# First attention: second query tile first, three of four turned units copied by ScalarE; expert tiles: first weights fetched by DMA

### What does this kernel compute?

```
# layer 0 attention
kv_c = rms_norm(x @ W_kv) * g_kv;  q_c = x @ W_q
q = concat([heads(q_c @ W_qdec), rope(heads(q_c @ W_qrope))])
k = concat([heads(kv_c @ W_kdec), rope(heads(x @ W_krope))])
v = heads(kv_c @ W_vdec)
out = softmax(causal(q @ k.T / sqrt(40))) @ v;  out @ W_o
# layer 1 experts
for i in range(E):
    wi = w_flat[:, i:i + 1]
    h = relu(einsum('nd,hd->nh', x_flat * wi, w1[i]) + b1[i])
    y = einsum('nh,dh->nd', h, w2[i]) + b2[i]
    out = where(wi > 0, y, out)
x = layernorm(x + ...)
```

### Which lines change?

- The first attention takes its two quads of the second query tile first, then the one of the first tile; everything that follows a tile (gathering, denominators, residual, moments) takes tile e ^ 1.
- Its rotary steps go q, q, k, k, q, q, k, k instead of four q, then four k, and the scores of the first quad wait for four of the eight sums, those of the second quad for all.
- Its turned units 0, 1 and 2 are copied by ScalarE, unit 3 by VectorE (before: 0 and 2 by ScalarE, 1 and 3 by VectorE).
- In the expert tiles GpSimd's copy of the tile's first weights (SBUF to SBUF) is replaced by a DMA from DRAM, issued by SyncE, into four buffers instead of three; the loads of token groups are woven between them.

```diff
-        self.units = [(0, heads, P) for heads in early] + [(1, heads, SEQ) for heads in late]
+        early, late = [(0, heads, P) for heads in early], [(1, heads, SEQ) for heads in late]
+        self.units = late + early if late_first else early + late
+        self.late_first = late_first
-        self.first_late = len(early) // 4
+        self.second = len(late if late_first else early) // 4
...
-        return "act" if j % 2 == 0 or (self.thin and q % self.quads == 0 and j == 1) else "dve"
+        return "act" if j % 2 == 0 or (j == 1 and (self.late_first or (self.thin and q % self.quads == 0))) else "dve"
...
+        def tile_of(e):
+            return e ^ 1 if hd.late_first else e
...
+                steps.wait_q_and_k(pe, S, 2 * i + b, q)
                 if q == 0:
-                    steps.wait_q_and_k(pe, S, 2 * i + b)
...
-        self.kinds = ["rms", "cq", "ck"] + ["q"] * 4 + ["k"] * 4 + ["v"]
+        self.kinds = ["rms", "cq", "ck"] + ["q", "q", "k", "k"] * 2 + ["v"]
...
-    def wait_q_and_k(self, pe, S, seq):
-        pe.wait_ge(S["k_ready"], seq + 1 + CREDIT)
-        pe.wait_ge(S["rope_added"], 8 * (seq + 1) + CREDIT)
-        pe.wait_ge(S[self.out_of(1)], self.nth_out(seq, 1) + CREDIT)
+    def wait_q_and_k(self, pe, S, seq, q):
+        if q == 0:
+            pe.wait_ge(S["k_ready"], seq + 1 + CREDIT)
+            pe.wait_ge(S["rope_added"], 8 * seq + 4 + CREDIT)
+            pe.wait_ge(S[self.out_of(1)], self.nth_out(seq, 1) + CREDIT)
+        if q == 1:
+            pe.wait_ge(S["rope_added"], 8 * seq + 8 + CREDIT)
...
-            w1 = [sb(f"w1{i}", [P, BANK]) for i in range(3)]
+            w1 = [sb(f"w1{i}", [P, BANK]) for i in range(4)]
+            w1_in = [sem(f"w1_in{i}") for i in range(4)]
...
-                for G in range(GROUPS):
-                    if G >= 3:
-                        sp.wait_ge(summed, 4 * (G - 2) + CREDIT)
+                def load(G):
                     rows = x_sorted[G * BANK:(G + 1) * BANK, :].rearrange("(t p) d -> p t d", p=P)
                     sp.dma_start(xin[G % 3][:, :, :], rows).then_inc(loaded[G % 3], 16)
+                load(0)
+                for n in range(NT):
+                    if n >= 4:
+                        sp.wait_ge(h_mm, n - 3 + CREDIT)
+                    e = expert(sp, n)
+                    sp.dma_start(w1[n % 4][:, :], core.dram["l1_w1"][:, bass.ds(e * BANK, BANK)]).then_inc(w1_in[n % 4], 16)
+                    if n < 2:
+                        load(n + 1)
+                    elif n >= 7 and n % 4 == 3 and n // 4 + 2 < GROUPS:
+                        sp.wait_ge(summed, n - 3 + CREDIT)
+                        load(n // 4 + 2)
...
-                    for n in behind(0):
-                        if n >= 3:
-                            pool.wait_ge(h_mm, n - 2 + CREDIT)
-                        e = expert(pool, n)
-                        pool.tensor_copy(w1[n % 3][:, :], w("l1_w1")[:, bass.ds(e * BANK, BANK)]).then_inc(w1_copied, 1)
...
-                        pe.wait_ge(w1_copied, n + 1 + CREDIT)
+                        pe.wait_ge(w1_in[n % 4], 16 * (n // 4 + 1) + CREDIT)
```

More of the change, by code:

```diff
@@ L523, with __init__ @@
     H = 16
-    def __init__(self, dv, per, early, late, place, column):
+    def __init__(self, dv, per, early, late, place, column, late_first=False):
         self.dv, self.per, self.place, self.column = dv, per, place, column
@@ L573 @@
     place=lambda h: (h % 4 * 32, 32, h // 4, h // 4),
-    column=lambda h: (h // 8, h % 4, h // 4 % 2))
+    column=lambda h: (h // 8, h % 4, h // 4 % 2),
+    late_first=True)
 L1_HEADS = Narrow(
@@ L677, in end_of @@
         def end_of(e):
-            return (e // 2) * NQ + (hd.first_late - 1, NQ - 1)[e % 2]
+            return (e // 2) * NQ + (hd.second - 1, NQ - 1)[e % 2]
         def all_quads(eng, slot):
@@ L786, in values @@
                     pe.wait_ge(S[steps.out_of(NS - 1)], total(i, 2 * per_lane, (s // NQ + 1) * per_lane) + CREDIT)
-                if q in (0, hd.first_late):
-                    pe.wait_ge(S["gathered"], total(i, 4, s // NQ * 2 + qt) + CREDIT)
+                if q in (0, hd.second):
+                    pe.wait_ge(S["gathered"], total(i, 4, s // NQ * 2 + (q > 0)) + CREDIT)
                 nb = kw // P
@@ L921, in residual @@
                 dve.wait_ge(S["projected"], 4 * i + e + 1 + CREDIT)
-                epilogue.dve(dve, core, B, S, i, e, x_tile(4 * i + e), YB[:, 0:DM])
+                epilogue.dve(dve, core, B, S, i, e, x_tile(4 * i + tile_of(e)), YB[:, 0:DM])
             def tile_stats(i, e):
@@ L928, in tile_stats @@
                 carry_waits(core, dve)
-                dve.bn_stats(B["stat"][:, :], x_tile(t)).then_inc(S["stats"], 1)
+                dve.bn_stats(B["stat"][:, :], x_tile(4 * i + tile_of(e))).then_inc(S["stats"], 1)
             def tile_aggregate(i, e):
@@ L935, in tile_aggregate @@
                 carry_waits(core, dve)
-                dve.bn_aggr(B["mv"][:, e % 4, :], B["stat"][:, :]).then_inc(S["aggregated"], 1)
+                dve.bn_aggr(B["mv"][:, tile_of(e) % 4, :], B["stat"][:, :]).then_inc(S["aggregated"], 1)
             def keep_moments(i, e):
@@ L1202, in alloc @@
         B["tt"] = [sb(f"tt{i}", [P, 2, SEQ]) for i in range(2)]
-    def wait_q_and_k(self, pe, S, seq):
+    def wait_q_and_k(self, pe, S, seq, q):
+        if q:
+            return
         pe.wait_ge(S["k_ready"], seq + 1 + CREDIT)
@@ L1313, in alloc, with chunk @@
         S["diagonal"] = sem("diagonal")
+    def chunk(self, j):
+        return self.kinds[:j].count(self.kinds[j])
     def copy_x(self, pool, core, B, S, b, seq):
@@ L1337, in pe @@
             return mm
-        c = self.rank(j) % 4 * P
+        c = self.chunk(j) * P
         w = F["q"][:, P + c:P + c + P] if kind == "q" else weight(core, 0, "l0_wkrope")[:, c:c + P]
@@ L1370, in pool @@
             pool.wait_ge(S[self.out_of(j)], self.nth_out(seq, j) + CREDIT)
-            r = self.rank(j)
-            tt = B["tt"][r % 2]
+            tt = B["tt"][self.rank(j) % 2]
             dst = B["q"][b] if kind == "q" else B["kx"][b]
-            pool.tensor_tensor(dst[:, r % 4, :], tt[:, 0, :], tt[:, 1, :], ALU.add).then_inc(S["rope_added"], 1)
+            pool.tensor_tensor(dst[:, self.chunk(j), :], tt[:, 0, :], tt[:, 1, :], ALU.add).then_inc(S["rope_added"], 1)
 def l1_attention(core, ctx, next_weights=()):
@@ L1819, in l1_ffn @@
             y_loaded = [sem(f"y_loaded{i}") for i in range(TILES // 4)]
-            (eps_set, gated, x_turned, x_out, w1_copied, h_mm, hidden, down, biased, summed, stats, moments, std_out, rstd_out,
+            (eps_set, gated, x_turned, x_out, h_mm, hidden, down, biased, summed, stats, moments, std_out, rstd_out,
              y_ready, turned) = [sem(s) for s in (
-                 "eps_set", "gated", "x_turned", "x_out", "w1_copied", "h_mm", "hidden", "down", "biased", "summed", "stats",
+                 "eps_set", "gated", "x_turned", "x_out", "h_mm", "hidden", "down", "biased", "summed", "stats",
                  "moments", "std_out", "rstd_out", "y_ready", "turned")]
@@ L1886, in slot @@
                         for c in range(4):
-                            mm = pe.matmul(HB[n % 2][:, c * P:(c + 1) * P], w1[n % 3][:, c * P:(c + 1) * P], xT[n % 2][:, :],
+                            mm = pe.matmul(HB[n % 2][:, c * P:(c + 1) * P], w1[n % 4][:, c * P:(c + 1) * P], xT[n % 2][:, :],
                                            start=True, stop=True)
```

### Where does the old version spend its time?

How to read it: one execution, slowest core, us unless ns; L and a number is a source line. 1 busy time by engine, 2 the same in 40 slices (tenths; PEclk the granted TensorE clock), 3 DMA queues, 4 the chain that set the end, 5 groups by cost and what they waited for, 6 DMA issues and landing times. The chain is left out here.

```text
span 2811.5 us, 72090 instructions
## 1 busy us (share of the span) xinstructions
PE 2346.5 (83%) x21404; PEld 1820.4 (65%) x21404; DVE 1896.4 (67%) x8141; ACT 1388.9 (49%) x3317; POOL 1383.5 (49%) x1580
## 2 busy tenths in 40 slices
PE   6888888778689981869999799958987999999986
PEld 4666666545366660757777577747775777777755
DVE  4666666656488873657888579965655777777746
ACT  2333333322366650546666456635554666666624
POOL 4666666400366654547787365623332554554401
PEclk9999999989799995989999899989998999999978
DMA  2000000033100001220000100000000000000001
GB/s 73 3 0 0 0 0 0 20 80 68 70 2 0 0 22 57 63 84 2 0 0 0 39 2 1 0 0 2 0 0 23 2 0 0 0 0 0 0 1 31
DMA packets 38281, 45.51 MB, mean 16 GB/s; under 512 B 6160, under 2 KB 28777, under 8 KB 37804
## 3 DMA queue, kind: packets, MB, share of 16 engines
q1 hardware_dynamic: 35820, 38.89, 4.9%
q0 software_dynamic: 2304, 4.79, 0.5%
HBM read 36.62 MB, written 9.74 MB: 16 GB/s over the span
## 5 line engine op out<-in xcount | busy, mean ns | idle before, releaser
L1102 POOL TENSOR_TENSOR a_sm<-a_sm,a_top 128x512 f32<-128x512 f32 x512 | 523.5, 1040 | 281.2 <-DVE a_top L900 279.3
L1025 ACT ACTIVATE a_pr<-a_sm 128x512 f32<-128x512 f32 x512 | 315.2, 626 | 239.1 <-POOL a_sm L1102 151.0
L900 DVE CUSTOM_DVE_ANT_0 a_sm<-bank,cst 128x256 f32<-128x256 f32 (+1 forms) x1024 | 300.9, 352 | 106.6 <-PE bank L762 104.5
L776 PE MATMUL bank<-cst,a_pr 128*128 128x128 f32 x2304 | 310.3, 277 | 0.6 <-ACT a_pt L1035 0.3
L2910 POOL TENSOR_TENSOR a_pr<-a_sm,a_rden 128x512 f32<-128x512 f32 x192 | 197.1, 1047 | 228.2 <-DVE a_rden L2696 227.8
L776 PEld LDWEIGHTS bank<-cst,a_pr 128*128 128x128 f32 x2304 | 257.6, 142 | 33.4 <-issue 22.8
L908 DVE COPY a_pt<-bank 128x512 f32<-128x512 f32 x272 | 186.5, 686 | 131.7 <-PE bank L776 131.6
L1035 ACT ACTIVATE a_pt<-bank 128x512 f32<-128x512 f32 x304 | 177.1, 588 | 87.7 <-PE bank L776 83.7
L2670 DVE CUSTOM_DVE_ANT_0 a_sm<-bank,cst 128x256 f32<-128x256 f32 (+1 forms) x512 | 149.8, 353 | 52.4 <-PE bank L2554 45.2
L796 PEld LDWEIGHTS bank<-a_pt,a_v 128*32 128x32 f32 x4608 | 119.0, 109 | 99.8 <-issue 89.0
L796 PE MATMUL bank<-a_pt,a_v 128*32 128x128 f32 x4608 | 155.7, 275 | 17.7 <-issue 6.8
(11 more groups left out here) (493 smaller groups left out, 5971.4 us busy)
## 6 DMA issues: line engine op xcount, KB each, us to landing
f_spread<-gate_rows SPq DMA_DIRECT2D x16, 512.0 KB, 7.1
W<-in_l_w SPq DMA_DIRECT2D x2, 2048.0 KB, 9.8
x_sorted<-in_l_blank SPq DMA_DIRECT2D x4, 660.0 KB, 7.5
f_xin<-x_sorted SPq DMA_DIRECT2D x10, 264.0 KB
X<-in_x SPq DMA_DIRECT2D x4, 512.0 KB, 8.4
a_bias<-bias_rows SPq DMA_DIRECT2D x1, 2048.0 KB, 7.6
X<-y_rows SPq DMA_DIRECT2D x8, 256.0 KB, 4.9
out_x<-X SPq DMA_DIRECT2D x8, 256.0 KB, 2.3
```

Of the source, the lines that this page charges most:

```text
L776: mm = pe.transpose(tbank[j % 2][:, c * P:(c + 1) * P], pr[j][:, c * P:(c + 1) * P], ident)
L900: ins = dve.tensor_tensor_reduce(sm[j][:, m * kw:(m + 1) * kw], sbank[j][:, m * kw:(m + 1) * kw], mk, 1.0, 3.0e38, ALU.add, ALU.min, top[: ...
L1025: act.activation(pr[j][:, :], sm[j][:, :], ACT.Exp, scale=-1.0).then_inc(S["probs"], 1)
L1102: pool.tensor_tensor(whole, whole, top[:, qt, a:a + m].unsqueeze(2).to_broadcast([P, m, kw]), ALU.subtract).then_inc(S["shifted"], 1)
```

### How long did it take before?

| what | value |
| --- | --- |
| profiled execution, its own time | 2813.41 us |
| its span | 2811.5 us |
| mean granted TensorE clock | 0.943 |
| TensorE busy over the span | 2346.5 us (83%) |
| VectorE busy | 1896.4 us (67%) |
| ScalarE busy | 1388.9 us (49%) |
| GpSimd busy | 1383.5 us (49%) |
| 40 weight copies of the expert tiles on GpSimd, first and last start | 1127.8 and 1219.4 us, median 622 ns each |

### What was predicted before the run?

The prediction took TensorE to set the pace in the first attention and to be busy for 71.81 of 75 us in the expert tiles: 2811 - 48 (attention) + 3 (expert tiles) = 2766 us, between 2744 and 2790.

### What happened to the run time?

| | before | after |
| --- | --- | --- |
| time, median | 2809.98 us (2808.35 to 2811.08, 4 runs) | 2720.80 us (2717.62 to 2722.82, 4 runs) |
| profiled execution, its span | 2811.5 us | 2721.0 us |
| mean granted TensorE clock | 0.943 | 0.943 |
| first shift of the first attention starts | 46.4 us | 46.8 us |
| first copy of the normalisation that follows the attention | 555.9 us | 478.7 us |

What follows compares the result with a forecast made beforehand.

Steps and rivals of the forecast that it cites:

- 48 us for the attention: First attention: 80% of 60 us of TensorE waits should go, a gain of 48 us.
- 3 us of loss for the expert tiles: Expert tiles: dropping 40 GpSimd copies gains almost nothing, and a later first fetch adds 3 us.
- VectorE's late bank emptying: First attention: TensorE idles 14.0 + 12.9 us in 400 before lane products; most of the 26.9 us should go.
- GpSimd's late key sum: First attention: TensorE idles 20.6 us in 400 before a sequence's first scores; all of it should go.
- The sum of the waits: First attention: TensorE waits of 47.5 us in 400, or 60 us over the 505 us of 48 quads.
- The discount of 20%: First attention: some freed time meets new waits, so 80% of 60 us is taken, 48 us.
- A floor of 9.1 us a quad: First attention: TensorE, at 10.5 us a quad, cannot go under its busy time of 9.1 us.
- the split wait: First attention: scores wait for four of eight rotary sums, so the 20.6 us in 400 should go.
- the copy: First attention: unit 1's 690 ns copy moves to ScalarE; masks and bank emptying come up to 2 us earlier.
- New waits: First attention: some of the freed time will meet new waits, so only 80% of 60 us is gained.
- The fetches: Expert tiles: 256 KB loads land in 4.9 us; if late, 40 tiles wait over 1.5 us each, 60 us; slower 0.06.

### Why the direction was right and the size too small

The time fell by 89.2 us (2809.98 to 2720.80 us), where 45 us were forecast, and ended below the range of 2744 to 2790 us. The main cause of the measured outcome is that VectorE, which runs its instructions in order, no longer waits for TensorE to turn unit 1 with two masks and the emptying of the projection lanes still behind it. With that copy alone put back at its old place the kernel took 2791.3 us, 70.5 us more. With the copy left on VectorE but moved behind the fourth mask it took 2727.3 us. So 64 of the 70.5 us were the place of one instruction of 0.69 us in each quad; whether the masks or the lanes behind it weighed more was not separated. Two terms of the forecast sum failed: 48 us for the attention, which gained 77.2 us, and 3 us of loss for the expert tiles, which gained 9.8 us.

- **What bounds the stage.** The prediction had TensorE set the pace, with idle time from VectorE's late bank emptying and GpSimd's late key sum. The mechanism was right: TensorE idled 43.6 us in 300 before and 2.9 us after, at about 97 matmuls a quad in both.
- **The sum of the waits, the term that failed.** The prediction added 20.6, 14.0 and 12.9 us of waits in 400 us, 60 us over the stage, and took 80% of it because "TensorE cannot go under 9.1 us a quad". The attention gained 77.2 us. Two waits of the same kind were left out, in the same view of the kernel before, both for VectorE's masks:

```profile
L809 PE MATMUL bank<-W,a_on 128*128 128x128 f32 x104 | 17.1, 287 | 5.3 <-DVE a_top L900 5.3
...
L826 PE MATMUL bank<-cst,a_rx 128*128 128x128 f32 x50 | 10.3, 287 | 5.4 <-DVE a_top L900 5.4
```

  They are 10.7 us in 400, 13.5 us over 505 us. The discount of 20% was another 12 us, and 48 + 13.5 + 12 = 73.5 us, all of TensorE's idle time. About 4 us of idle time are left after the change (2.9 us in 300), so some 8 us of the 77.2 came out of time that counts as busy. For the discount there was no ground. A floor of 9.1 us a quad leaves 67 us over 48 quads of 10.5 us, more than the 60 us of waits; and 9.1 us came from one window of 110 us, while in the window of 300 us 256.40 busy us and 28.75 quads (115 shifts) make 8.92 us. Nor is busy time a floor: TensorE now needs 8.70 us a quad, 8.61 of them busy. 256.40 us for 2797 matmuls are 91.7 ns each, 297.09 us for 3336 are 89.1 ns, and the kinds that stood behind a wait got shorter: the two above from 287 to 274 and 273 ns, the last product of a sequence from 301 to 274 ns. Why they count shorter was not measured. The Trainium skill warns of this under "Perfetto Trace Analysis", section "Identifying the Most-Contended Engine": matmul occupancy is a poor measure of how close TensorE is to its limit, and the busy share of weight loads a better one. This trace agrees that weight loads follow the work more closely: they rose from 195.60 to 235.46 us in 300, by 20%, as the matmuls did by 19%, while TensorE's own busy time rose by 16%. But with TensorE idle for only 2.9 us of 300 their share is 78%, so here that share does not show how near the limit is.
- **How the gain divides.** The prediction gave about 26 us to the split wait (20.6 us in 400) and 34 us to the copy. The runs show 70.5 us for the copy, and 10.0 us for order, steps and split wait together (7.0 us by the end of the attention). With only the split wait undone the kernel took 2731.5 us, 10.7 us more than after, so no gain of the reordering beyond this wait is shown. With the copy at its old place, order, steps and split wait gained 6.1 us of the attention: in 300 us TensorE's 15.8 us of waits for GpSimd went, and its waits for VectorE's masks and lanes grew from 27.8 to 32.5 us. With the old order, steps and wait kept, the copy on ScalarE gained 70.2 us of the attention (555.9 against 485.7 us).
- **New waits.** Those that the prediction feared did not come. ScalarE took on 48 copies and is busy for 145.62 of 300 us, where it was for 108.37.
- **The expert tiles, the other term that failed.** The prediction read TensorE at 71.81 of 75 us busy as bound, so that removing 40 GpSimd copies would gain almost nothing, and added 3 us for late fetches. They gained 9.8 us, 8.2 of them between the first and the last scaling of a tile. VectorE's chain from the end of one tile's product to the scaling of a later tile set the pace at 2.29 us a tile: the weight load that turns the scaled tile waited for it 33 times, 10.4 us in all, and after the change 4 times, 2.2 us. TensorE's matmul rows hid most of this: 71.81 us for 554 matmuls are 130 ns each, and 64.77 us for 542 after are 120 ns. On VectorE the sum of two SBUF tiles took 710 ns (median) while GpSimd copied, and 273 ns without. With GpSimd's copies put back into a spare buffer the sum took 710 ns again and the tiles 89.1 us instead of 80.5. The Trainium skill has the rule under "SBUF — State Buffer", section "Who interferes with whom": a VectorE instruction with two SBUF inputs contends with a GpSimd instruction that reads SBUF, and the ports that they share are an exclusive lock. The trace agrees that the sum is held until the copy ends: GpSimd's copy runs from 1180.37 to 1180.99 us, and the sum that started at 1180.43 us ends at 1181.15 us. In the attention after the change, VectorE's sum of 128x512 with one input in PSUM (start 315.88 us) took its usual 0.69 us beside two shifts of GpSimd (315.36 to 317.40 us).
- **The fetches.** They were feared at 4.9 us; they land in 3.4 us (median of 40), and TensorE waited for one of them, once, for 0.6 us.

Of the 89.2 us, then, 70.5 are the copy, about 10 the split wait, and 8.3 the end of GpSimd's copies: 88.8 us, undone one at a time. The 8.3 us are known only to 9 us either way by the times; by the traces the tiles take 8.6 us longer with GpSimd's copies back. In the attention the parts hardly interact: the copy is worth 71.1 us with the new order and 70.2 with the old one, the rest 7.0 and 6.1 us.

### What carries over to other kernels?

On an engine that works in order, price a wait by what stands behind it: move a copy that must wait for another engine behind the work that other engines wait for, or to an engine with room, before counting its own duration. Add up all waits of the bounding engine in the stage, not the longest ones, and do not take a modelled busy time as the floor; look at the waits of the weight loads, or at matmuls per microsecond. Where a "busy" stage has a steady period, check whether another engine's chain has the same period.

### What did the runs show of the hardware that was not expected?

- A copy of 128x512 from SBUF to SBUF on GpSimd (622 ns) stretched VectorE's sum of two 128x128 SBUF tiles from 273 to 710 ns (medians). VectorE's sum of 128x512 with one input in PSUM took 684 to 692 ns each time in the attention after, where GpSimd was busy for 239.45 of 300 us.
- 40 loads of 256 KB from DRAM, one each 2.06 us, landed in 3.4 us each (median) beside 264 KB group loads and indirect row stores, at 187 GB/s in that window; the row stores landed in 3.5 instead of 2.3 us, and nothing waited for them.
